# Transposes by block turns on VectorE and a DRAM scratch, in a kernel of chunked attention and a low-rank FFN on 8 cores

**Trace summary.** One profiled execution on the slowest core, in us unless ns is written; L12 is line 12 of the kernel. 1 busy time (PEld: TensorE's weight loads), 2 busy tenths in 40 slices (PEclk: granted clock), 3 DMA queues, 4 the chain that ended last, 5 costly groups with the idle time before them and its releaser, 6 DMA issues.

```text
span 1678.3 us, 33015 instructions; the slowest of 8 cores (1671.3 to 1678.3 us)
## 1 busy us (share of the span) xinstructions
PE 1632.8 (97%) x9936; PEld 768.7 (46%) x9936; DVE 892.1 (53%) x1689; ACT 967.9 (58%) x3029; POOL 479.2 (29%) x345
## 2 busy tenths in 40 slices
PE   5999999999999999999999999999999999999987
PEld 2444444444444444444444444444444444444433
DVE  3255364454635546465564646646466474755553
ACT  4535655556565565656566565565655656566573
POOL 2014132232222223133232223223233241332343
PEclk9999999999999999999999999999999999999998
DMA  9984536254361534535244362533535344341334
GB/s 192 182 168 110 142 73 138 70 108 126 73 170 39 135 99 100 134 74 149 63 107 123 73 170 40 136 97 97 137 66 135 81 98 130 78 121 38 102 69 108
DMA packets 290391, 182.58 MB, mean 109 GB/s; under 512 B 263600, under 2 KB 263600, under 8 KB 288688
## 3 DMA queue, kind: packets, MB, share of 16 engines
q1 hardware_dynamic: 287200, 163.18, 40.6%
q0 software_dynamic: 3024, 17.30, 5.7%
HBM read 95.51 MB, written 33.55 MB: 77 GB/s over the span
## 4 chain that ended last, share of the span: by engine, by line
PE 82%; ACT 7%; DVE 4%; issue 3%; DMA 2%; POOL 0%; DVEq 0%; SPq 0%; ACTq 0%; POOLq 0%; another core or an unknown queue 0%
PE B L450 22%; PE B L578 13%; PE B L590 12%; PE B L548 12%; PE B L462 10%; ACT Ex L956 4%; PE B L552 3%; PE B L531 2%; PE B L493 2%; PE B L438 2%; DVE negm L788 2%; PE B L524 2%; DMA U<-L_ffn_U 1%; PE B L510 1%; ACT L956 1%
## 5 line engine op out<-in xcount | busy, mean ns | idle before, releaser
L956 ACT ACTIVATE Ex<-B,negm 128x128 bf16<-128x128 f32 x992 | 353.1, 381 | 371.5 <-DVE negm L788 371.3
L395 POOL TENSOR_TENSOR Ex<-Ex,rz 128x1024 bf16<-128x1024 bf16 x124 | 235.0, 1895 | 848.4 <-DVE rz L814 848.4
L936 ACT ACTIVATE H_rot<-B,small 128x512 bf16<-128x512 f32 x480 | 326.5, 687 | 169.7 <-PE B L578 169.1
L578 PE MATMUL B<-P_fm,V 128*128 128x512 bf16 x1024 | 297.4, 379 | 1.0 <-DVE P_fm L751 1.0
L590 PE MATMUL B<-H_rot,U 128*128 128x512 bf16 x960 | 278.2, 379 | 0.4 <-DMA U<-L_ffn_U 0.4
L548 PE MATMUL B<-wo,attn 128*128 128x512 bf16 x1024 | 248.3, 386 | 11.6 <-ACT attn L973 4.6
L408 POOL TENSOR_TENSOR out_st<-out_st,bob 128x1024 f32<-128x1024 f32 x64 | 150.3, 2355 | 296.2 <-DMA out_st<-L_attn_hidden_states 292.5
L462 PE MATMUL B<-wv,xn_fm 128*128 128x512 bf16 x960 | 226.8, 379 | 0.0
L450 PE MATMUL B<-xn_fm,wq 128*128 128x512 bf16 x960 | 219.3, 379 | 2.5 <-ACT q_fm L943 2.0
L956 ACT ACTIVATION_READ_ACCUMULATOR Ex<-B,negm 128x1 f32 x992 | 218.6, 220 | 0.0
L450 PE MATMUL B<-xn_fm,wk 128*128 128x512 bf16 x960 | 216.9, 379 | 0.0
(11 more groups left out here) (95 smaller groups left out, 1635.3 us busy)
## 6 DMA issues: line engine op xcount, KB each, us to landing
out_st<-L_attn_hidden_states SPq DMA_DIRECT2D x64, 512.0 KB, 4.9
out<-out_st SPq DMA_DIRECT2D x64, 512.0 KB, 3.3
x_ring<-L_attn_hidden_states SPq DMA_DIRECT2D x57, 512.0 KB, 8.6
x_ring<-L_attn_hidden_states POOLq DMA_DIRECT2D x7, 512.0 KB, 28.6
V<-L_ffn_V POOLq DMA_DIRECT2D x2, 1024.0 KB, 24.3
U<-L_ffn_U POOLq DMA_DIRECT2D x2, 1024.0 KB, 30.2
wq<-L_attn_wq POOLq DMA_DIRECT2D x2, 1024.0 KB, 37.5
wk<-L_attn_wk POOLq DMA_DIRECT2D x2, 1024.0 KB, 48.8
```

What stands on the lines that cost most here:

```text
L395: gp.tensor_tensor(e, e, rz1[:, 8 * (n % 2):8 * (n % 2) + 8].unsqueeze(2) .to_broadcast([128, 8, 128]), ALU.mult).then_inc(p_norm, 1)
L578: mm = pe.matmul(out[:], V1[:, (g * 2 + rc) * 128:(g * 2 + rc + 1) * 128], P_fm[:, rc * 512:(rc + 1) * 512], start=(rc == 0), stop=(rc == 1))
L936: ac.activation(h_of(i, g), B[b][:], AF.Gelu_apprx_tanh, bias=b1_f[:, g:g + 1]).then_inc(read[b], 1)
L956: ex = ac.activation(ex_of(n)[:, (4 * r + p) * 128:(4 * r + p + 1) * 128], B[S_EVEN + r][:, p * 128:(p + 1) * 128], AF.Exp, bias=negm[:, o ...
```

**Timings so far.**

- device time, median of 3: 1679.67 us (1678.79 to 1681.3)
- span of the profiled execution: 1678.3 us (slowest of 8 cores; cores 1671.3 to 1678.3)
- TensorE matmuls busy: 1632.8 us (97%)
- VectorE busy: 892.1 us (53%)
- ScalarE busy: 967.9 us (58%)
- GpSimd busy: 479.2 us (29%)
- share of 16 DMA engines taken by the hardware queues: 40.6%
- DMA packets, under 512 bytes: 290391, 263600
- AT<-Ex transposes by DMA: x122, 3.7 us from issue to landing
- xn_fm<-xn_tm transposes by DMA: x56, 3.1 us from issue to landing
- statistics of one x tile on VectorE: two of 0.68 us and one of 0.21 us
- normalising one x tile on VectorE: 0.79 us

**Reference program.**

```python
xn = _layernorm(x, axis=-1)                    # x: (8, 8192, 1024) float32
x = x + attn(xn) + ffn(xn)

def attn(x):                                   # H = 16 heads, D = 64, chunks of T = 128, C = 64
    q, k, v = proj(wq, bq), proj(wk, bk), proj(wv, bv)
    s_intra = jnp.einsum('bhctd,bhcsd->bhcts', q, k) * scale
    intra = jnp.einsum('bhcts,bhcsd->bhctd', softmax(s_intra), v)
    k_means, v_means = k.mean(axis=3), v.mean(axis=3)
    s_inter = jnp.einsum('bhctd,bhjd->bhctj', q, k_means) * scale
    s_inter = jnp.where(causal[None, None, :, None, :], s_inter, -jnp.inf)
    inter = jnp.einsum('bhctj,bhjd->bhctd', softmax(s_inter), v_means)
    return jnp.einsum('bse,fe->bsf', merge_heads(intra + inter), wo) + bo

def ffn(x):                                    # RANK = 256, D_FF = 4096
    P = jnp.einsum('bsd,dr->bsr', x, U1)
    H = gelu(jnp.einsum('bsr,rf->bsf', P, V1) + b1)
    Q = jnp.einsum('bsf,fr->bsr', H, U2)
    return jnp.einsum('bsr,rd->bsd', Q, V2) + b2
```

**Patch.** The DMA transposes of the probabilities and of the normalised x are replaced. VectorE now turns 32 x 32 blocks (`blocks`, `xn_blocks`) into new tiles TT and xn_bl; SP's queue writes these to a scratch in DRAM and reads them back in four DMAs, each to 32 partitions, which brings the blocks into place. `blocks(n)` stands in VectorE's program behind `inverses(n)` and waits for GpSimd's two products of step n (`p_norm`, `p_a2`). The evictions of the values and of the attention product (`v_out`, `av_out`) in the attention stage move from VectorE to ScalarE. The x ring shrinks from four tiles to two, so statistics and normalisation of a super-chunk are done in two pairs; the rows of x are dealt to tiles by every fourth token, and the layout of xn_fm and AT changes accordingly. At the start all first four x tiles are loaded on SP's queue, the transposes wait for the identity alone, V1 and U2 arrive in four pieces each, and the first low-rank product is computed per tile of tokens. The values of the first super-chunk are computed in another order of halves.

```diff
--- before.py
+++ after.py
...
-    xn_tm = sb("xn_tm", [128, 2 * 1024], BF16)
+    xn_tm = sb("xn_tm", [128, 1024], BF16)
+    xn_bl = sb("xn_bl", [128, 4096], BF16)
+    TT = sb("TT", [128, 1536], BF16)
...
+
+        return xn_of(i)[:].rearrange("p (s e f) -> p e s f", s=4, e=8)[:, ec]
+
+    def xn_slot(t):
+
+        return TT[:, 0:1024] if t < 8 and t % 2 else xn_tm[:]
+
+    def at_cols(n, blk):
+
...
             def load_x(t):
                 if t < 4 * nsc:
-                    sp.wait_ge(v_xn, t - XR + 1)
-                    sp.dma_start(out=x_tile(t),
-                                 in_=x_h[t * 128:(t + 1) * 128, :]).then_inc(d_x[t % XR], 16)
-
-            def turn_xn(t):
-
-                st, sl = t % 4, t % 2
-                if st == 0:
-                    sp.wait_ge(*full_of(("p", t // 4 - 1, 1)))
-                    sp.wait_ge(*full_of(("v", t // 4 - 1, 7)))
-                sp.wait_ge(v_xn, t + 1)
-                sp.dma_start_transpose(
-                    out=xn_fm[:].rearrange("p (ec f) -> p ec f", ec=8)[:, :, st * 128:st * 128 + 128],
-                    in_=xn_tm[:, sl * 1024:(sl + 1) * 1024]).then_inc(d_xt[sl], 16)
+                    i, j = t // 4, t % 4
+                    sp.wait_ge(v_xn, t - 1)
+                    sp.dma_start(out=x_tile(t), in_=x_h[512 * i:512 * i + 512, :].rearrange(
+                        "(q j) e -> j q e", j=4)[j]).then_inc(d_x[t % 2], 16)
+
+            def turn_xn(i):
+
+                sp.wait_ge(v_tx, 4 * i - 4)
+                if i > 2:
+                    sp.wait_ge(d_xt, 64 * (i - 2))
+                sp.dma_start(out=scr_x, in_=xn_bl[:]).then_inc(d_wx, 16)
+                sp.wait_ge(*full_of(("p", i - 1, 1)))
+                sp.wait_ge(*full_of(("v", i - 1, 7)))
+                sp.wait_ge(d_wx, 16 * (i - 1))
+                for c in range(4):
+                    sp.dma_start(out=xn_fm[32 * c:32 * c + 32, :].rearrange("a (p f) -> a p f", p=4),
+                                 in_=scr_x.rearrange("(p a) (c f) -> c a p f", p=4, c=4)[c]
+                                 ).then_inc(d_xt, 16)
...
             def turn(n):
 
-                sp.wait_ge(p_norm, n + 1)
-                sp.wait_ge(p_a2, n + 1)
+                sp.wait_ge(v_t, n + 1)
+                if n >= 2:
+                    sp.wait_ge(*turn_of(n - 2))
+                sp.dma_start(out=scr[n % 2], in_=TT[:]).then_inc(d_w, 16)
                 if n > last + 1:
                     sp.wait_ge(*full_of(("av", n - 2)))
                 elif n and n <= last:
                     sp.wait_ge(*full_of(("av", n - 1)))
-                sp.dma_start_transpose(out=at_of(n).rearrange("p (b r) -> p b r", b=12),
-                                       in_=ex_of(n)).then_inc(d_tr[n % 2], 16)
+                sp.wait_ge(d_w, 16 * (n + 1))
+                for c in range(4):
+                    sp.dma_start(out=at_of(n)[32 * c:32 * c + 32, :].rearrange("a (p f) -> a p f", p=4),
+                                 in_=scr[n % 2].rearrange("(p a) (c f) -> c a p f", p=4, c=4)[c]
+                                 ).then_inc(d_at[n % 2], 16)
 
...
-            sp.dma_start(out=x_tile(0), in_=x_h[0:128, :]).then_inc(d_x[0], 16)
-            sp.dma_start(out=ident_b[:], in_=identb_c.ap()).then_inc(d_cst, 16)
+            for t in range(4):
+                sp.dma_start(out=x_tile(t),
+                             in_=x_h[t * 128:(t + 1) * 128, :]).then_inc(d_x[t], 16)
+                if t == 1:
+                    sp.dma_start(out=ident_b[:], in_=identb_c.ap()).then_inc(d_id, 16)
...
                     if i + 1 < nsc:
-                        for t in range(4 * i + 4, 4 * i + 8):
-                            turn_xn(t)
+                        turn_xn(i + 1)
                     store(4 * i - 2)
                     store(4 * i - 1)
                     load_res(4 * i + 1)
                     load_res(4 * i + 2)
-                    for t in range(4 * i + 8, 4 * i + 12):
-                        load_x(t)
+                    load_x(4 * i + 8)
+                    load_x(4 * i + 9)
                 for s in range(8):
                     turn(8 * i + s)
+                    if s in ((1, 2) if i else (2, 3)):
+                        load_x(4 * i + 10 + s - (1 if i else 2))
                     if i == 0 and s < 2:
-                        load_x(8 + 2 * s)
...
 
-            for t in range(1, 4):
-                gp.dma_start(out=x_tile(t),
-                             in_=x_h[t * 128:(t + 1) * 128, :]).then_inc(d_xp[t], 16)
+            gp.wait_ge(d_x[1], 16)
             load(U1, u1_h, 0, 2048, d_u1)
-            for j in range(2):
-                load(V1, v1_h, 4096 * j, 4096 * j + 4096, d_v1[j])
...
+
+            def low_rank_of(st):
+
+                pe.wait_ge(*read_of(("xnt", st)))
+                for rc in range(2):
+                    key = ("p", 0, rc)
+                    out = free_for(pe, key)
+                    for dc in range(8):
+                        mm = pe.matmul(out[:, st * 128:st * 128 + 128],
+                                       U1[:, (rc * 8 + dc) * 128:(rc * 8 + dc + 1) * 128],
+                                       xn_first[:, st * 1024 + dc * 128:st * 1024 + dc * 128 + 128],
+                                       start=(dc == 0), stop=(dc == 7), skip_group_check=True)
+                    if st == 3:
+                        mm.then_inc(full_of(key)[0], 1)
...
                               vm_bd[:, (4 * hf + p) * 128:(4 * hf + p + 1) * 128],
-                              at_of(n)[:, 1024 + p * 128:1024 + (p + 1) * 128],
+                              at_cols(n, 8 + p),
                               start=(p == 0), stop=False, skip_group_check=True)
                 for p in range(4):
                     for r in range(2):
                         f = (4 * hf + p) * 128 + r * 64
                         mm = pe.matmul(B[AVB][64 * r:64 * r + 64, p * 128:(p + 1) * 128],
                                        v_tile(c)[:, f:f + 64],
-                                       at_of(n)[:, (4 * r + p) * 128:(4 * r + p + 1) * 128],
+                                       at_cols(n, 4 * r + p),
                                        start=False, stop=True, skip_group_check=True)
                 mm.then_inc(full[AVB], 1)
...
 
-            pe.wait_ge(d_cst, 48)
-            for t in range(4):
-                xn_turn(t)
+            pe.wait_ge(d_id, 16)
+            xn_turn(0)
+            xn_turn(1)
             pe.wait_ge(d_u1, 16)
             for t in range(2, 4):
-                pe.wait_ge(*read_of(("xnt", t)))
-            for rc in range(2):
-                low_rank(0, rc)
+                low_rank_of(t - 2)
+                xn_turn(t)
+            low_rank_of(2)
+            low_rank_of(3)
             ffn(0)
             for j in range(16):
...
+                    ve.wait_ge(d_xp[t - 4], 16)
                 else:
-                    ve.wait_ge(d_xp[t % XR], 16 * (t // XR + 1))
-                if st == 0 and t:
+                    ve.wait_ge(d_x[t], 16)
+                if t >= 8:
+                    ve.wait_ge(v_xn, t - 3)
+                elif st == 0 and t:
                     ve.wait_ge(v_xn, t)
...
                 ve.bn_aggr(mv[:, 2 * st:2 * st + 2], st6).then_inc(v_stat, 1)
 
             def ln_apply(t):
-                st, sl = t % 4, t % 2
-                ve.wait_ge(s_rstd, t // 4 + 4 if t >= 4 else t + 1)
-                if t >= 10:
-                    ve.wait_ge(d_xt[sl], 16 * (t // 2 - 4))
+                st = t % 4
+                ve.wait_ge(s_rstd, rstd_count(t))
+                if t > 8:
+                    ve.wait_ge(v_tx, t - 8)
                 elif t >= 2:
                     ve.wait_ge(*full_of(("xnt", t - 2)))
-                ve.tensor_scalar(xn_tm[:, sl * 1024:(sl + 1) * 1024], x_tile(t),
+                ve.tensor_scalar(xn_slot(t), x_tile(t),
                                  mv[:, 2 * st:2 * st + 1], rstd[:, st:st + 1],
                                  ALU.subtract, ALU.mult).then_inc(v_xn, 1)
+
+            def xn_blocks(t):
+
+                ve.wait_ge(v_xn, t + 1)
+                if t == 8:
+                    ve.wait_ge(v_xn, 8)
+                elif t % 4 == 0:
+                    ve.wait_ge(d_wx, 16 * (t // 4 - 2))
+                out = xn_bl[:].rearrange("p (c e b j) -> p j e c b", c=4, e=8, j=4)
+                ve.transpose(out[:, t % 4], xn_tm[:].rearrange("p (e c a) -> p e c a", e=8, c=4)
+                             ).then_inc(v_tx, 1)
+
+            def blocks(n):
+
+                if n:
+                    ve.wait_ge(d_w, 16 * n)
+                else:
+                    ve.wait_ge(*full_of(("xnt", 7)))
+                out = TT[:].rearrange("p (c k b) -> p k c b", c=4, k=12)
+                e = ex_of(n).rearrange("p (k c a) -> p k c a", k=12, c=4)
+                ve.wait_ge(p_norm, n + 1)
+                ve.transpose(out[:, 0:8], e[:, 0:8])
+                ve.wait_ge(p_a2, n + 1)
```

(130 more changed lines are left out.)

10 lines of the change are left out of this document (5 added, 5 removed).

**Effect.** The kernel now needs 21.8% more time.

The changed kernel takes 2045.03 us (median of 4 runs, 2041.22 to 2049.11) against 1679.23 us of the kernel before on the same chip: 1.2175 times as long, 95% interval 1.2155 to 1.2196. That is 366 us more, where 145 us more were forecast.

What follows compares the result with a forecast made beforehand. TensorE set the pace, so VectorE's longer serial steps would be paid in full in each attention stage: 1680 + 145 (15 stages) + 5 (DRAM transfers) - 5 (start) = 1825 us, range 1740 to 1900.

Steps and rivals of the forecast that it cites:

- the right loop: Attention stages: VectorE waits in program order for GpSimd before turning blocks, and only then takes the next step's maxima.
- step lengths: Attention stage: bare step 9.3 us, against about 8.25 us set by TensorE before; layernorm work comes on top in some steps.
- The direction: Whole kernel: slower given 0.89, same 0.04, faster 0.07.
- A step without layernorm work: Attention stage: 8.6 us after the maxima, plus one more eviction of 0.69 us, gives 9.3 us.
- one with layernorm statistics: Attention stage: two of the eight steps hold statistics, about 1.6 us on top of 9.3 us.
- The turns of the probabilities: VectorE, each attention step: block transposes priced at the reductions' rate, 0.64 us for 512 columns, so 1.28 us then 0.64 us.
- One with a layernorm apply and a block turn of x: Attention stage: two of the eight steps hold an apply and its block transpose, about 2.1 us on top of 9.3 us.
- the subtraction behind the loop: Each of 15 attention stages: 81.8 us against 66.00, less what TensorE gives back, leaves about 9.7 us, 145 us in all.
- the loop's 81.8 us: Eight steps of an attention stage on VectorE: 8 x 9.3 + 3.2 + 4.2 = 81.8 us.
- give-back: Stage end: TensorE needs neither the last GpSimd work nor last turn (4.1 us); its lead of banks returns some 2 us.
- The start: Kernel start: gains some 5 us, as first transposes no longer wait for small constants and the low-rank product follows each tile.
- The round trip through DRAM: Two transfers through DRAM in place of one: perhaps 5 us, at the end.

**Why the prediction was wrong: the right loop, step lengths nearly right, but TensorE gave nothing back.**

The measured outcome is 2045.03 us against 1679.23 us. **The main cause** is a serial loop on VectorE in each step of the attention stages. Its block turn of the probabilities stands right behind the reciprocals and must wait for GpSimd's products; the maxima that the next step's exponentials need stand behind the turn. Once the probabilities reached TensorE by a DMA transpose as before, with the turns left in that place, the kernel still took 2010.65 us. With the same turns moved behind the next step's maxima it took 1769.26 us. Nothing but the order on VectorE differs between these two, and it is worth 241 us of the 366. In these two kernels nothing read the turned blocks; the later place was not tried with the transfers through DRAM. With the turns left out and those transfers kept, the kernel took 1853.48 us, 191.6 us less than after the change.

**The direction and the mechanism were right.** The forecast was that VectorE waits in program order for GpSimd, and that the steps get longer than TensorE's work in them. VectorE waits 120 times, 169.4 us, for GpSimd in front of the block turn (20.6 us with the turns moved).

**The step lengths were nearly right.** A step without layernorm work was put at 9.3 us and measured 9.1 to 9.2 (the first of a stage 9.9 to 10.2); one with layernorm statistics at 10.9 us, measured 10.7. The turns of the probabilities had been put at 1.28 and 0.64 us from the rate of reductions and take 1.25 and 0.67 us. One with a layernorm apply and a block turn of x was put at 11.4 us and measured 12.4 and 11.7: the turn of x had been priced like that of the probabilities and takes twice as long for the same 1024 columns.

```profile
L807 DVE STREAM_TRANSPOSE TT<-Ex 128x1024 bf16<-128x1024 bf16 x124 | 154.2, 1244 | 169.4 <-POOL Ex L431 169.4
...
L795 DVE STREAM_TRANSPOSE xn_bl<-xn_tm 128x1024 bf16<-128x1024 bf16 x56 | 137.9, 2463 | 7.2 <-DVE xn_tm L783 2.9
```

These are lines of the page's section 5, busy us and mean ns of one behind the bar. The two differ in their output: TT is written in runs of 32 columns, xn_bl with a stride of four columns.

**The step that failed is the subtraction behind the loop.** The forecast took the loop's 81.8 us for eight steps, subtracted TensorE's 66 us, and then gave back 6 us per stage, because TensorE would not need the last turn and runs a few banks ahead. That left 9.7 us a stage. Between the maxima of a stage's eight steps lie seven spacings, and one more runs over the next FFN. Measured in super-chunk 9, counted from 0, the seven got 17.5 us longer (74.0 against 56.5 us), and the one over the FFN another 4.4 us (49.1 against 44.7 us). From the second stage's start to that of the last but one, 13 super-chunks, it is (1600.9 - 1314.3) / 13 = 22.0 us each. Nothing came back. Even without the give-back the forecast would have been 15.8 us. The other 6.2 us are the dearer turn of x (74.0 us for the seven spacings where the forecast's steps give 72.5), seven spacings that before took 56.5 us and not seven eighths of 66 us, and the rest over the FFN. That the last turn is not needed in the stage saves nothing, since the loop's lag stays with TensorE: it waits for AT at the stage's end, for the last step but one, and again inside the next FFN, where the last product with the values stands, 1.65 and 2.43 us.

```profile
1068.16 0.38 PE L575 MATMUL B<-AT,vm_bd 128*128 128x128 bf16 x4 [1.65 <-DMA AT<-scr]
...
1078.33 0.58 PE L575 MATMUL B<-AT,vm_bd 128*128 128x128 bf16 x4 [2.43 <-DMA AT<-scr]
```

The transfer is not all of it: with AT by DMA transpose and the turns left in place the stretch over the FFN still measured 48.8 us. There TensorE waited 14 times, 32.1 us, for VectorE's eviction of that last product, which stands behind two applies and two block turns of x in VectorE's program.

**Half clock was left out of the sum.** An idle stretch of TensorE can be followed by a stretch at the lower of its two clock levels, and the forecast priced stalls at their own length. These are windows of the kernel after: 4 us at a granted clock of 0.50 (1.2 GHz) after 3.75 us without work, and 7 us at full clock (2.4 GHz). The first column after the window is its length, the one behind PE's busy time its weight loads.

```profile
1024.00:1028.00 4.00, 3.63 (x9) 1.35 (x10) 0.82 (x4) 3.53 (x14) 1.31 (x1) 0.50 0.59 159
...
1035.00:1042.00 7.00, 6.70 (x51) 3.23 (x50) 4.85 (x10) 2.31 (x6) 2.46 (x2) 1.00 0.33 91
```

```profile
1024.37 3.57 PE L599 MATMUL B<-wo,attn 128*128 128x512 bf16 x8 [3.75 <-DVE E L877]
...
1042.81 1.89 PE L511 MATMUL B<-wv,xn_fm 128*128 128x512 bf16 x8
```

Eight matmuls of 512 columns take 3.57 us there and 1.89 us here. The Trainium skill, page "TensorE: Matmul & The Clock Gate", Part 1, gives 426.7 and 215.7 ns from start to start for such matmuls at the two levels. The trace agrees: from 1042.81 to the next group at 1044.54 us it is 1.73 us for eight, 216 ns each, and from 1024.37 to 1027.74 us it is 3.37 us, 421 ns each. Over the kernel TensorE was busy 101.7 us longer for the same products (1734.5 against 1632.8 us), with a granted clock of 0.949 on the slowest core against 0.994. The new layout of AT and xn_fm is not the reason: in stages at full clock the matmuls of 128 columns that read AT and the value means take 216 to 219 ns in the kernel after and 219 ns in the kernel before, and with the probabilities back on the DMA transpose and the new layout of xn_fm kept, the keys' matmuls still take 379 ns on average, as before. Not all of the 101.7 us is lost time, since part of it only replaces waiting for VectorE. With the turns moved the clock is back at 0.986 to 0.988.

**The first stage and the end were priced too low.** The start was to gain 5 us and the first stage to lose 9.7 us like the others. TensorE's first matmul came at 10.37 instead of 12.98 us, and the first attention stage began only 1 us earlier. By the start of the second stage the kernel was 48 us behind (253.0 against 205.2 us). Part of this is the x ring of two tiles: the loads of tiles 8 and 9 stand behind the turns of steps 0 and 1 on SP's queue, VectorE waits 9.55 and 10.66 us for them, and without those two waits the second stage started 18 us earlier, of which about 6 us showed in the time of the kernel, and those not clear of the noise. That was missed, though the queue's order is in the diff. From the start of the last stage but one to the end the kernel got 189.4 - 158.8 = 30.6 us longer, 17 of them in that super-chunk and 14 in the last stage, where 9.7 and 5 us were forecast. Of the 220 us that the forecast missed, some 160 lie in the 13 super-chunks in the middle, 43 ahead of them and 16 behind them.

**The round trip through DRAM was priced too low as well: 5 us were forecast, at the end alone.** TensorE's waits name it first, with 147.6 us. Taking it away alone gave 34 us, 9 of them by the start of the second stage (244.0 against 253.0 us) and 18 from the start of the last but one on (171.2 against 189.4 us). It is worth more once VectorE's loop is out of the way. With the block turns left out and the round trip kept, the kernel took 1853.48 us and still waited 85.9 us for AT; without the round trip, and with the turns kept but moved, it took 84 us less. In the kernel before, one DMA transpose took 3.7 us from issue to landing; now the write takes 2.3 us and the four reads behind it 1.7 us to issue and 2.3 us to land, all after the block turn. The Trainium skill, page "VectorE: DVE Perf Modes", section "The three transpose paths", says that VectorE turns only 32 x 32 blocks, independently. No run here tests that by itself; in this kernel it is what the transfers are for, since they bring the turned blocks into place.

**What is not settled.** After the DMA transpose and the moved turns, 1769.26 - 1679.23 = 90 us are left. By the starts of the stages, 23 us lie in the first one, about 65 us in the next 13 super-chunks (5.0 us each), and 2 us behind them. In super-chunk 9 the two spacings with an apply and a block turn of x are 10.4 and 9.7 us against 7.2 and 8.2 us in the kernel before, and the one over the FFN 47.5 against 44.7 us, while the other five are together shorter than before. About 2 of the 5.0 us stand in the applies: with the turns moved, those inside the stages run beside GpSimd's products and take 1.5 to 2.2 us from the second stage on, where nearly all take 0.8 us in the kernel after. The first line is of the kernel with the moved turns, the second of the kernel after:

```profile
1085.34 1.77 DVE L783 TENSOR_SCALAR xn_tm<-x_ring,mv,rstd 128x1024 bf16<-128x1024 f32 x1
...
1006.33 0.77 DVE L783 TENSOR_SCALAR xn_tm<-x_ring,mv,rstd 128x1024 bf16<-128x1024 f32 x1
```

How much of the rest the turn of x makes was not tried; the statistics in two pairs, the smaller x ring and the evictions moved to ScalarE are in it too. The three parts (241, 34 and 90 us) come from taking things away in this order, and another order would share them differently.

**What to carry to other kernels.**

Before work is moved to an idle engine, look for what it must wait for and for what stands behind it in that engine's program. VectorE was 53% busy and had room for the turns, yet 1.9 us of work a step lengthened every step, since it waited for a slower engine ahead of the one operation that the next step needed; placed behind that operation, the same work took 241 us less (with the probabilities on a DMA transpose, so that nothing waited for the turned blocks). The largest row in a list of waits names who came last and not what sets the period: 147.6 us of waiting for a transfer were worth 34 us while the loop stood. And where the bound engine is to lose time, price each stage by its period against the period before, without a give-back that no row shows (9.7 us a stage were forecast, 22.0 us measured), and add the stretch at half clock behind a stall.

**What the runs showed of the hardware.**

A VectorE block turn of 128 x 1024 bf16 took 1244 ns when its output was written in runs of 32 columns, and 2463 ns when it was written with a stride of four columns of 2 bytes. What in the access makes the difference was not isolated. A VectorE normalisation of 128 x 1024 from float32 to bf16 took 0.8 us by itself; in the kernel with the turns moved it took 1.5 to 2.6 us where GpSimd's multiplication ran beside it throughout. The change cut the DMA packets from 290391 to 133379, and those under 512 bytes from 263600 to 15184, while the share of the engines' time only fell from 40.6% to 36.6%, as the bytes of the hardware queues grew from 163.18 to 229.79 MB. Fewer and larger packets did not shorten the path: one transfer of 3.7 us to landing was replaced by a write of 2.3 us and, behind it, reads of 1.7 us to issue and 2.3 us to land.
